# The first two steps of attention: projections first, scores by turns into two pairs of banks

### Which function is being tuned?

```python
h = tok(x)                       # embedding, then 4 layers: layernorm, gated convolution and scan
h = h + attn(layernorm(h))       # 32 sequences of 256 rows, D = 192, 12 heads of 16
h = h + ffn(layernorm(h))

def attn(h):
    q = (h @ wq.T + bq) * HEAD_DIM ** -0.5
    k = h @ wk.T + bk
    v = h @ wv.T + bv
    q, k, v = split_heads(q), split_heads(k), split_heads(v)
    q, k = p_rope(q, positions), p_rope(k, positions)
    p = softmax(einsum('bqd,bkd->bqk', q, k))
    return merge_heads(einsum('bqk,bkd->bqd', p, v)) @ wo.T + bo
```

### What was edited?

Steps 2 and 3 get an order of their own (`filling`). On TensorE all projections of a step come first, then the six groups of heads, each group's scores one group behind its heads. Scores of sequences 0 and 1 go by turns into `B_ST` (even groups) and `B_S` (odd groups), so a group waits for the maxima of the group before the last. VectorE takes the variances first, then the saves of the projections and the rest of the rows, then five maxima in a row; in step 2 the last residual of the layers moves ahead of these. ScalarE and GpSimd follow that order; GpSimd places the first values at the start of step 3, and rounds the rows ahead of the first rotation. The first transposed scores wait for the maxima of group 4 of sequence 1.

```diff
--- before.py
+++ after.py
@@ -332,6 +332,15 @@
 
         EARLY = 2
 
+        def elsewhere(n, g):
+
+
+            return isinstance(n, int) and n < 2 and g % 2 == 0
+
+        def filling(m):
+
+            return isinstance(m, int) and EARLY <= m < EARLY + 2
+
         def steps2(eng, step):
 
             for m in range(EARLY, LEAD2):
@@ -649,22 +658,31 @@
 
             steps(pool, step, True)
 
+            def place_v(it):
+                n, s = it
+                wait(pool, v_saved, n + 1)
+                wait(pool, av_done, 3 * (n - 1))
+                nc.gpsimd.tensor_tensor(
+                    v_aug[:, s, :, :, 0:DH], v_rows[:, s].rearrange("p k (h d) -> p k h d", d=DH),
+                    b_qkv[:, 2 * D:3 * D].rearrange("p (h d) -> p h d", d=DH)[:, None].broadcast_to([P, 2, H, DH]),
+                    ALU.add).then_inc(v_placed, 1)
+
             def step2(at):
+                if filling(at(None)) and at(3) is not None:
+                    place_v(at(3))
                 inverse_deviation2(at(None))
                 rounded_there(at(None), at(0))
-                if at(1) is not None:
+                if filling(at(None)):
+                    round_rows2(at(0))
                     rotate(at(1), 0)
-                round_rows2(at(0))
+                elif at(1) is not None:
+                    rotate(at(1), 0)
+                    round_rows2(at(0))
+                else:
+                    round_rows2(at(0))
                 it = at(3)
-                if it is not None:
-
-                    n, s = it
-                    wait(pool, v_saved, n + 1)
-                    wait(pool, av_done, 3 * (n - 1))
-                    nc.gpsimd.tensor_tensor(
-                        v_aug[:, s, :, :, 0:DH], v_rows[:, s].rearrange("p k (h d) -> p k h d", d=DH),
-                        b_qkv[:, 2 * D:3 * D].rearrange("p (h d) -> p h d", d=DH)[:, None].broadcast_to([P, 2, H, DH]),
-                        ALU.add).then_inc(v_placed, 1)
+                if it is not None and not filling(at(None)):
+                    place_v(it)
                 it = at(1)
                 if it is not None:
                     n, s = it
@@ -926,11 +944,17 @@
                     return
                 n, s = it
                 wait(pe, tr_saved, 6 * n + g + 1)
-                wait(pe, max_done, 6 * n + g)
+                if isinstance(n, int) and n < 2:
+                    if n == 0 and g == 0:
+                        pe.wait_ge(x_updated, ITEMS)
+                    wait(pe, max_done, 6 * n + g - 1)
+                else:
+                    wait(pe, max_done, 6 * n + g)
+                pair = B_ST if elsewhere(n, g) else B_S
                 for t in range(2):
                     for j in range(2):
                         q = slice(HS * j, HS * j + HS)
-                        last = nc.tensor.matmul(B_S[j][:, t * S:(t + 1) * S], q_t[q, s, g, t * P:(t + 1) * P],
+                        last = nc.tensor.matmul(pair[j][:, t * S:(t + 1) * S], q_t[q, s, g, t * P:(t + 1) * P],
                                                 k_t[q, s, g, :], start=True, stop=True)
                 last.then_inc(s_done, 1)
 
@@ -938,6 +962,9 @@
                 if it is None:
                     return
                 n, s = it
+                if isinstance(n, int) and n == 0 and g == 0:
+
+                    pe.wait_ge(max_done, 6 + 5)
                 wait(pe, mt_placed[s], 16 * (n - s) + 32)
                 if not alternating(m) or m == SEQ + 2 and g == 0:
                     wait(pe, exp_done, 6 * n + g)
@@ -1106,6 +1133,33 @@
                     pe.wait_ge(inp_step, 2 * ITEMS)
                 elif isinstance(at(None), int) and at(None) == EARLY + 2:
                     pe.wait_ge(x_updated, ITEMS)
+                if filling(at(None)):
+
+
+                    if not early:
+                        emptied(at, 3, tr_saved, 6, 6)
+                    turn_x1(at(1), True)
+                    scores(at(3), 5)
+                    project_qk(at(1), 0)
+                    project_qk(at(1), 1)
+                    emptied(at, 1, qk_saved, 2, 1)
+                    project_v(at(1))
+                    emptied(at, 1, v_saved, 1, 1)
+                    turn_heads(at(2), 0)
+                    emptied(at, 1, qk_saved, 2, 2)
+                    for g in range(1, 6):
+
+                        if g == 5:
+                            emptied(at, 2, tr_saved, 6, 5)
+                        if g == 4:
+                            emptied(at, 3, mt_saved, 1, 1)
+                        turn_heads(at(2), g)
+                        scores(at(2), g - 1)
+                        if g == 3:
+                            turn_max(at(3))
+                    if early:
+                        turn_x1(at(0), False)
+                    return
                 for g in range(6):
                     if g == 1:
                         emptied(at, 2, tr_saved, 6, 1)
@@ -1400,6 +1454,19 @@
                     save_x1(1, False)
                 elif isinstance(at(None), int) and at(None) == EARLY + 2:
                     act.wait_ge(x_updated, ITEMS)
+                if filling(at(None)):
+                    save_x1(at(1)[0], True)
+                    for g in range(6):
+                        save_heads(at(2), g)
+                        if g == 2:
+                            high_parts(at(1), 0)
+                        elif g == 3:
+                            save_max(at(3))
+                        elif g == 4:
+                            high_parts(at(1), 1)
+                    if early:
+                        save_x1(at(0)[0], False)
+                    return
                 for g in range(6):
                     if g == 1:
                         if at(1) is not None:
@@ -1705,7 +1772,8 @@
                 wait(dve, s_done, 6 * n + g + 1)
                 wait(dve, mt_done, n - 1)
                 nc.vector.tensor_reduce(mx[:, s].rearrange("p t (j h) -> p j t h", j=2)[:, :, :, g],
-                                        B_SS.rearrange("p j (t k) -> p j t k", t=2), AX, ALU.max).then_inc(max_done, 1)
+                                        (B_SST if elsewhere(n, g) else B_SS).rearrange("p j (t k) -> p j t k", t=2),
+                                        AX, ALU.max).then_inc(max_done, 1)
 
             def save_qk(it, t):
                 if it is None:
@@ -1869,18 +1937,27 @@
                     wait(dve, rstd2_ready, m)
                     wait(dve, xn1_ready, min(m, SEQ) if isinstance(m, int) else m)
                     wait(dve, xn2_ready, m - 6)
+                if filling(m):
+                    norm_variances(first, second)
+                    if early:
+                        save_y(item(ITEMS - 1))
+                        residual(item(ITEMS - 1))
+
+                        dve.wait_ge(s_const, 6)
+                        dve.wait_ge(s_identb, 1)
+                        dve.wait_ge(x_updated, ITEMS)
+                    save_qk(at(1), 0)
+                    save_qk(at(1), 1)
+                    save_v(at(1))
+                    rest_of_rows2(m, first)
+                    for g in range(5):
+                        maxima(at(2), g)
+                    return
                 maxima(at(2), 0)
                 if norm:
                     norm_variances(first, second)
                 quantise(at(7), 2)
                 save_qk(at(1), 0)
-                if early:
-                    save_y(item(ITEMS - 1))
-                    residual(item(ITEMS - 1))
-
-                    dve.wait_ge(s_const, 6)
-                    dve.wait_ge(s_identb, 1)
-                    dve.wait_ge(x_updated, ITEMS)
                 normalise(at(5), 0)
                 maxima(at(2), 1)
                 save_qk(at(1), 1)
```

### What did one profiled run look like?

The page is one execution under the profiler, slowest core; times in us unless marked ns, Lnnn a source line. Parts: engine busy times, 40 slices in busy tenths (PEclk is TensorE's granted clock), DMA queues, the critical chain, the costliest instruction groups (busy, mean ns, idle before and its releaser), DMA issues.

```text
span 1568.6 us, 36660 instructions
## 1 busy us (share of the span) xinstructions
PE 1498.4 (96%) x11441; PEld 1219.4 (78%) x11441; DVE 1347.2 (86%) x3200; ACT 1241.1 (79%) x2686; POOL 850.2 (54%) x1400
## 2 busy tenths in 40 slices
PE   4899999999999999999999998999999999999996
PEld 3688888888888888888888886677777777777763
DVE  5799999999999999999999986677888888788864
ACT  4678869898888798888888964777777787777774
POOL 7888854543334343333333236566666666666643
PEclk9889989999999999999999997999999999999998
DMA  5634201010000000000000000000000000000000
GB/s 107 147 61 83 31 1 34 1 35 0 0 1 1 1 1 0 0 1 1 1 0 0 1 1 1 2 8 13 12 11 11 16 11 11 11 11 11 11 17 26
DMA packets 24445, 27.16 MB, mean 17 GB/s; under 512 B 3104, under 2 KB 22432, under 8 KB 24352
## 3 DMA queue, kind: packets, MB, share of 16 engines
q1 hardware_dynamic: 16672, 19.70, 4.1%
q0 software_dynamic: 7680, 6.30, 3.2%
HBM read 14.58 MB, written 6.29 MB: 13 GB/s over the span
## 4 chain that ended last, share of the span: by engine, by line
PE 71%; POOL 11%; ACT 7%; DVE 6%; issue 5%; DMA 0%; ACTq 0%; DVEq 0%; POOLq 0%
PE banks L731 9%; PE banks L749 7%; PE banks L1001 7%; PE banks L740 6%; PE banks L969 6%; POOL x L463 5%; PE banks L919 5%; PE banks L953 5%; PE banks L933 4%; PE banks L854 3%; PE banks L822 3%; PE banks L905 2%; PE banks L908 2%; PE banks L858 2%; PE banks L1025 2%
## 5 line engine op out<-in xcount | busy, mean ns | idle before, releaser
L1707 DVE TENSOR_REDUCE mx<-banks 128x4 f32<-128x1024 f32 x192 | 234.2, 1220 | 45.0 <-PE banks L933 44.5
L1312 ACT ACTIVATE probs<-banks 128x1024 f32<-128x1024 f32 x192 | 195.4, 1019 | 80.1 <-PE banks L953 76.6
L529 POOL TENSOR_TENSOR x<-x,bo_row 128x768 f32<-128x768 f32 (+1 forms) x64 | 119.9, 1873 | 130.7 <-DVE ucr_r L1568 130.7
L731 PE MATMUL banks<-ht,w_uv 128*128 128x512 f32 x576 | 169.6, 403 | 11.5 <-ACT sv_l L1286 9.4
L505 POOL TENSOR_TENSOR lnt<-mv,const 128x4 f32<-128x4 f32 x64 | 27.1, 423 | 269.7 <-DVE mv L1533 269.7
L1559 DVE SCALAR_TENSOR_TENSOR uc_h<-u_h,vec,uc_h 128x512 f32<-128x512 f32 x192 | 154.2, 803 | 2.3 <-issue 1.7
L731 PEld LDWEIGHTS banks<-ht,w_uv 128*128 128x128 f32 x576 | 107.2, 194 | 43.9 <-issue 19.0
L731 PE MATMUL banks<-ht,w_uv_rest 128*128 128x512 f32 x384 | 121.4, 398 | 0.0
L953 PE MATMUL banks<-q_t,k_t 64*128 64x256 f32 x768 | 108.1, 333 | 3.7 <-ACT probs L1312 2.3
L1542 DVE SCALAR_TENSOR_TENSOR xs<-x,rstd,xs 128x192 fp32r<-128x192 f32 x256 | 93.6, 426 | 20.5 <-ACT xs L1263 20.5
L1559 DVE SCALAR_TENSOR_TENSOR uc_l<-u_l,vec,uc_l 128x256 f32<-128x256 f32 x192 | 104.2, 543 | 7.8 <-issue 3.5
(11 more groups left out here) (189 smaller groups left out, 4732.1 us busy)
## 6 DMA issues: line engine op xcount, KB each, us to landing
out_dram<-y_out SPq DMA_DIRECT2D x32, 192.0 KB, 2.0
x<-pos SPq DMA_DIRECT2D x12, 384.0 KB
raw_z<-w_z_dram SPq DMA_DIRECT2D x4, 704.0 KB, 5.3
raw_uv<-w_uv_dram SPq DMA_DIRECT2D x4, 576.0 KB, 3.9
q_t<-mx_t SPq DMA_DIRECT2D x64, 6.0 KB
emb<-w_qkv_dram SPq DMA_DIRECT2D x1, 864.0 KB
w_o<-w_o_dram SPq DMA_DIRECT2D x1, 768.0 KB
x<-embedding_dram,idx POOLq DMA_INDIRECT x48
```

What stands on the lines that cost most here:

```text
L529: nc.gpsimd.tensor_tensor(rows, rows, bo_row[:, l, :][:, None, :].broadcast_to([P, CT, D]), ALU.add).then_inc(x_biased, 1)
L731: last = nc.tensor.matmul(out[:], w, r[:], start=(k == 0), stop=(k == len(passes) - 1))
L1312: act.activation(probs[:, (s + g // 2) % 2, g % 2, :].rearrange("p (j k) -> p j k", j=2), (B_SST, B_SS)[pair_of(m, g)], ACT.Exp, scale=flo ...
L1707: nc.vector.tensor_reduce(mx[:, s].rearrange("p t (j h) -> p j t h", j=2)[:, :, :, g], B_SS.rearrange("p j (t k) -> p j t k", t=2), AX, AL ...
```

### What were the times without the change?

| what | value |
|---|---|
| measured time, median of 3 | 1574.83 us |
| the profiled execution's own time, and its span | 1570.74 us, 1568.6 us |
| busy over the span: TensorE, VectorE, ScalarE, GpSimd | 96%, 86%, 79%, 54% |
| chain that ended last, by engine | PE 71%, POOL 11%, ACT 7%, DVE 6% |
| step 2: its first and last turned heads on PE start at | 948.04 and 961.85 us |
| step 3: last scores of sequence 0 start at | 963.33 us |
| step 4: first transposed scores, first exponential's table load start at | 978.49, 979.27 us |
| idle in 960 to 998 us: maxima waiting for scores | 9.7 us in 10 waits |
| idle in 960 to 998 us: heads' saves waiting for turned heads | 9.9 us in 6 waits |
| three projection matmuls of 384 columns, at 967.62 and at 988.77 us | 1.29 us, 0.80 us |
| granted clock, 980 to 990 us, and each 10 us after | 0.66, then 1.00 |

### What did the forecast say?

No engine was taken as full: TensorE and VectorE exchange one pair of score banks, with projections between. Gains of 1.6 and some 0.5 us, about 2 us, gave 1572.5 us, between 1567 and 1576.5; chance 0.88 within 0.5%.

### Did it help?

Change in run time: -0.31%.

The kernel after took 1565.15 us, median of 14 runs, and the kernel before, measured beside it in as many, 1569.78 us. The ratio is 0.9969 with a 95% interval of 0.9958 to 0.9981: faster by 4.6 us (1569.78 - 1565.15), between 3.0 and 6.6. One of the 14 executions of the kernel after took 2282.3 us at a mean granted clock of 0.55; the ratio leaves it out, and the median of the other 13 is 1564.63 us. The three runs shown ahead of the prediction (1574.83 us) had stood 5 us above the later median, so the difference is what to judge by.

The account below looks back on a forecast made before the run.

Parts of the forecast that it names:

- where the change acts: Steps 2 and 3, 30.5 us from step 2's first heads to the first transposed scores; their gain comes through once.
- nothing from step 2: Step 2: projections no longer overlap with maxima, so five maxima end near 963 us, as now; no gain expected.
- The mis-sized term: Step 2: projections with their saves were expected to take until about 954.5 us, before first maxima near 956.5.
- 1.6 us from step 3: Step 3, fifth maxima's end to first transposed scores: 13.7 us forecast where the trace has 15.3.
- The chain that was foreseen: Step 3: last maxima 1.8, statistics and variances 0.9, inverse deviation 2.7, rounding 0.9, rest of rows 1.2, five maxima 6.2 us.
- 0.5 us from the first wait: Some 0.5 us more gained from the first wait of 0.67 us, which projections now fill.
- the clock: TensorE: full clock sooner with denser work gains more, a fall gains less; either worth a few microseconds at most.
- The way to the other side: Slower-clock heads and scores, late high parts at step 4's first heads: both steps lose 2 us, time 1579 us.

### Why was the prediction right in its direction and wrong in its size?

**The main cause.** Step 2 of the attention pipeline got 3.4 us shorter (16.8 to 13.4 us, means of three traces each), out of 3.8 us for all the changed steps (2 to 4) and 4.6 us in the timed runs (interval 3.0 to 6.6). Part of the 3.4 is the luck of one trace at the full clock; at like clocks step 2 is 2.1 to 3.1 us shorter. The new order needs the second pair of score banks: with the new order and one pair the kernel took 1569.7 us, level with the kernel before, because the groups, with nothing between them, ran 1.9 to 2.2 us apart while scores waited for maxima; at the same clock step 2 took 16.9 us there and 13.4 us with the second pair. With both, the projections are done in one piece and the maxima then follow each other 1.4 us apart on average at the lower clock and 1.2 us at the full one, near VectorE's own 1.23. With both in step 2 alone, the changed steps took 46.0 us in one trace, against 46.8 for the full change and 50.6 before.

That the second pair needs the new order is shown less well. With two pairs in the old order the kernel took 1569.9 us, but there the layers' last residual stood in the second pair and held step 2's scores for 2.4 us; step 3, where it was not in the way, kept its 15.3 us. The change also moves this residual ahead of the first maxima. In the kernel before it holds up the second maxima, and TensorE waits 1.4 to 1.6 us in all for maxima in step 2. So up to some 1.5 us of the gain might be had from the second pair and the earlier residual without the new order; no run separates this.

**Right: where the change acts.** The prediction confined it to two steps of 15.2 us and expected their gain to come through once. From step 5's first transposed scores to the end of the program the three traces of before took 571.9 to 572.3 us and those of after 571.4 to 572.5.

**Wrong, the step that failed: nothing from step 2.** The prediction expected step 2's fifth maxima to end as late as before, since its projections no longer overlap with maxima. Counted from the last row sums of the layers, it let the projections and their saves take until 7.6 us, the first maxima start at 9.6 us and the fifth end at 16.1 us, against 16.3 before. Measured in two traces of the kernel after, the saves ended at 5.1 and 6.6 us, the first maxima started at 7.0 and 8.4 us and the fifth ended at 13.8 and 15.2 us; in the third, at the full clock, the first two were 5.1 and 7.0 us. The 2 us between the saves and the maxima were right, and the five maxima took 6.8 us, near the 6.5 that were assumed. The mis-sized term was the projections. They start at 1.3 us, so with their saves they had been given 6.3 us; once they stand in one piece they take 3.8 us at the full clock, and 5.3 us with the clock low for 3 us of them. The worse of the two is still below the term. The prediction gives no working for it.

**Wrong: 1.6 us from step 3.** It gave 0.6 us (15.5 to 14.9 us, means of three traces). The chain that was foreseen is there, near the predicted sizes: sixth maxima, variances, inverse deviation and rounding on GpSimd in 3.6 us, the rest of the rows. But the five maxima after it took 7.2 us and not 6.2, mainly because the maxima of the sequence before are turned in the middle of the groups and the next heads wait 0.8 us for their bank, and they start 0.3 us late, since the first scores come later than the rows. And the last link, first transposed scores right behind the fifth maxima, is a wait that the change itself made: TensorE stands 1.4 us there. With the odd groups in the second pair, so that it waits for the fourth maxima, step 3 was 1.1 us shorter at nearly the same clock (13.3 against 14.5 us).

**Wrong: 0.5 us from the first wait.** It was to come from projections that fill the wait ahead of step 2's first heads. The first projections start 1.3 us after the row sums began, and the first heads had started 1.2 us after: one wait took the other's place.

**The direction was right by luck.** The two terms that made up the forecast gain, 1.6 and 0.5 us, gave 0.6 us and nothing. The gain came from the step that was to give nothing.

**Half right: the clock.** The prediction held that a clock that rises sooner or falls again is worth a few microseconds at most. That holds: among three traces of the same kernel after, the changed steps took 44.9, 47.0 and 48.6 us, with mean granted clocks in step 2 of 1.00, 0.77 and 0.68. But it does not explain the gain. The first trace of after has step 2 3.1 us shorter at a mean clock of 0.77 against 0.78. Over the whole program the mean granted clock was 0.9795 in the 13 timed executions of after and 0.9790 in 31 of before; among those 31, 0.001 of clock went with 0.7 us, so it accounts for some 0.4 us, an estimate.

**The way to the other side**, in which slower heads and scores and late high parts cost each step 2 us, did occur in part. Step 2's later heads and scores ran at the slower clock (0.75 and 0.79 us for four matmuls, against 0.54 and 0.50), but two pairs hide most of that behind maxima, and it cost 0.2 us a group, not 2 us a step. Step 4's first heads had no wait for high parts.

**The number itself.** 1572.5 us stood 2.3 us under a median of three runs that was 5 us too high; the kernel before has 1569.8 us over 14 runs. Against that the change moved 4.6 us, twice what was forecast. Of the 7.35 us between the forecast and the measured 1565.15 us, 5.05 are that first median and 2.3 the mis-sized gain.

Between the 3.8 us of the stretch and the 4.6 us of the timed runs lie 0.8 us, and the interval covers them. Three traces each can't say more.

### What carries over to other kernels?

In a pipeline's first steps, which lack their later stages, work that fills a wait between two engines may be moved out of it only if the wait is removed too. Here a second pair of buffers did that; without it the new order gained nothing. Before a second buffer is used, see what still lies in it: here a residual that was read late cost more than the buffer could give. Size work that is moved together by its own durations at both clock levels, not by what it took scattered between waits. Look also at which of two buffers is written last, for the next stage waits for that one: turning the parity took about 1.1 us off step 3 in the traces.

### What did the runs show of the hardware?

TensorE's granted clock fell from its full level (2.4 GHz) to the half (1.2 GHz) in these under-filled steps at a place that differs between executions of the same kernel. It fell after the unbroken products of the layers had given way to waits of 0.4 to 1.0 us. In one execution of after it was low for some 10 us in all over the three steps, in another for 27 us, and the same instructions took 44.9 and 48.6 us. The Trainium skill (TensorE: Matmul & The Clock Gate, "What's actually happening") says that the number of slow matmuls varies between runs of one and the same kernel; these traces agree. A single trace of each kernel is thus no measure of a difference of 3 us here.

The layers ahead of these steps are no steadier: their end moved between 941.8 and 946.9 us over eleven traces whose instructions up to there are the same.
